# ScalarE's logarithm and exponential for the rows' standard deviation, moved behind the head's squares in a gated cross-attention kernel

## The chip, the cores and the metric

The kernel runs on one core of one Trainium2 chip. The metric is the device time of one execution in microseconds (us). A core has a matrix engine (TensorE, PE in the profile; its weight loads are PEld), a vector engine (VectorE, DVE), an activation engine (ScalarE, ACT), a general engine (GpSimd, POOL) and a queue that issues transfers (SyncE, SP). Each engine executes its own list of instructions strictly in the written order, and an instruction that waits for a semaphore holds back all that is behind it on its engine.

## The reference

There are 16 batch elements of 256 rows and 256 features, in float32. For each of them:

- the rows of `x` are normalised (mean and variance over the 256 features), which gives the queries; keys and values are the context;
- gates are computed from query, key and value; the running sum of the forget gate's log-sigmoid and a running maximum give a decay matrix `D = exp(log_D - max_log_D)`, lower triangular, for each of 4 heads of width 64;
- `C = (q k^T / 8) * D`; the row sum of `C` gives the normaliser `max(|sum C|, exp(-max_log_D))`; `h = C v / (normaliser + 1e-6)`;
- each head of `h` is normalised over its 64 features, scaled, multiplied by `tanh(g_xattn)` and added to `x`;
- the result's rows are normalised again, multiplied by the signs of a 256x256 weight and by `tanh(g_ffn)`, and added.

So there are two normalisations of rows, each of which needs `1 / sqrt(variance + 1e-5)` for each of the 256 rows, and one of heads. The kernel gets an inverse root as `exp(-0.5 * ln(v))`, two ScalarE instructions.

## The kernel before

One batch element has two blocks of 128 rows (`NBLK`), and two chunks of 128 features (`NCH`). All work is software-pipelined over a step counter `n`, and every engine's order is written out by hand. Steps 0 to 2 are unrolled; the loop `for n in range(3, B + 1)` stands on ScalarE at L734, on TensorE at L985, on VectorE at L530, on GpSimd at L328 and on SP at L253. In step `n` five batch elements are in work: queries and gates of `p = n + 8`, the first row normalisation of `n + 9`, the decay matrix of `n + 1`, scores of `n`, values and head normalisation of `n - 1` and `n - 2`, and the second row normalisation and last product of `n - 3`. From step 8 on there is no `p` and no `n + 9` any more.

Names that matter here:

- `row_rsqrt(e, first, second)` (L573 to L582): on ScalarE, the logarithm `lnv` and the exponential `rs` of the variances of the first normalisation of element `first` and the second of element `second`. In step `n` it is called with `first = n + 9` and `second = n - 3` (L754).
- `norm1(p)` (L351): VectorE applies `rs` to `x` and writes `xn` (two instructions at L355). In step `n` it is `norm1(n + 9)`, in steps 3 to 6 only. TensorE's `turn_x(p)` (L787) transposes `xn` in the next step, into `bank_x`.
- `final(n)` (L434): VectorE applies `rs` to the last product, one step after `row_rsqrt`.
- `copy_gates(p)` (L594): ScalarE copies the turned gates `G`. TensorE's `ffn(n - 3)` (L896 to L906) waits for it: `pe.wait_ge(gates_copied, min(n + 12, B))`, since both use `bank_f`.
- `decay_exp(n + 1, h)` (L622): two exponentials for head `h` of the next element; `mask` on GpSimd (L290) follows each pair of heads.
- `head_abs`, `squares`, `norm_square`, `head_rsqrt` of `n - 1` (L637 to L654): the head's normaliser and norm on ScalarE. `head_abs` waits for the last value product of the step, `values(n - 1, 3)`. On VectorE `head_max`, `head_squares` and `head_z` (L392 to L406) stand between them: `nmax` needs `absd`, `ssq` needs `sq`, `zed` needs `ssq` and `nsq`, and `head_rsqrt` needs `zed`.
- The gates' chain, for groups of elements, in steps `n` of which `chain(n, part)` is not None: `gate_bias` and `soft_forget` in steps 3, 7 and 9; `summed_gates`, `copy_a`, `running_max` (L377, writes `m_row`), `turn_cols` (L832, waits for `m_done`) in steps 4, 8 and 10; `copy_cols` (L611) at the head of the step after. On VectorE `running_max` stands behind `norm1(n + 9)` (L549, L551), and `head_max` behind both. `exp_floor` on ScalarE and `clamp_floor` on GpSimd stand in steps 5, 9 and 11.
- `bank_x`, one PSUM bank, is used in turn by `turn_x`, `turn2(n - 3)` (the transpose for the last product), `summed_gates` and `turn_cols`: each waits until ScalarE has copied out what the one before it left (`copy_qT`, `copy_x2T`, `copy_a`, `copy_cols`; `take_x`, L781).

TensorE's order in a step is

```
scores(n,0) turn_x(p) values(n-1,0) values(n-1,1) turn2(n-3) gates(p) values(n-1,2) [summed_gates]
scores(n,2) turn_gates(p) values(n-1,3) ffn(n-3) [turn_cols]
```

Of the kernel before, what the change touches and what calls it, by code (L numbers as in the profile page):

```python
# [7 lines left out]
B, S, H = 16, 256, 256  # L8
# [21 lines left out]
def build(nc, x, ctx, ctxT, consts_a, consts_b, out):  # L30
# [11 lines left out]
    with es:  # L42
# [99 lines left out]
        def place(n):  # L142

            g = [n < stop for _, stop in GROUPS].index(True)
            return g, NH * (n - GROUPS[g][0])
# [30 lines left out]
        def need(eng, s, count):  # L176
            if count > 0:
                eng.wait_ge(s, count)

        def has(n):  # L180
            return 0 <= n < B
# [5 lines left out]
        def chain(n, part):  # L187

            return {3: 2, 7: 3, 9: 4}.get(n - part)
# [377 lines left out]
        def _(act):  # L567
# [5 lines left out]
            def row_rsqrt(e, first, second):  # L573

                lo, hi = (0 if has(first) else 2), (4 if has(second) else 2)
                if has(first):
                    act.wait_ge(mv1_done, 2 * first + 2)
                if has(second):
                    act.wait_ge(mv2_done, 2 * second + 2)
                nc.scalar.activation(lnv[:, e, lo:hi], mve[:, e, lo:hi, 1], ACT.Ln, bias=LN_EPS).then_inc(lnv_done, 1)  # L580
                act.wait_ge(lnv_done, e + 1)
                nc.scalar.activation(rs[:, e, lo:hi], lnv[:, e, lo:hi], ACT.Exp, scale=-0.5).then_inc(rs_done, 1)  # L582

            def copy_qT(p):
                act.wait_ge(qT_done, p + 1)
                need(act, qk_done, 4 * (p - NQ + 1))
                nc.scalar.copy(QT[:, p % NQ].rearrange("p c s -> p (c s)"), ps_q(p)).then_inc(qT_copied, 1)  # L587

            def copy_rows(p):
                act.wait_ge(gates_done, p + 1)  # L590
                need(act, gates_turned, p - 1)
                nc.scalar.copy(rows[p % 2][:], ps_gate(p)[:, 0:S]).then_inc(rows_copied, 1)

            def copy_gates(p):  # L594
                act.wait_ge(gates_turned, p + 1)
                nc.scalar.copy(G[:, :, p, :], ps_gate(p)[:, S:S + NBLK * NG].rearrange("p (k g) -> p k g", k=NBLK)).then_inc(gates_copied, 1)

            def soft_forget(g):
                w = rows_of(g)
                act.wait_ge(gf_done, g + 1)  # L600
                nc.scalar.activation(gabs[:, g, :, 0:w], gf[:, g, :, 0:w], ACT.Abs).then_inc(gabs_done, 1)
                act.wait_ge(gabs_done, g + 1)
                nc.scalar.activation(gexp[:, g, :, 0:w], gabs[:, g, :, 0:w], ACT.Exp, scale=-1.0).then_inc(gexp_done, 1)
                act.wait_ge(gexp_done, g + 1)
                nc.scalar.activation(gln[:, g, :, 0:w], gexp[:, g, :, 0:w], ACT.Ln, bias=1.0).then_inc(gln_done, 1)

            def copy_a(g):
                act.wait_ge(a_done, g + 1)
                nc.scalar.copy(a_row[0:rows_of(g), g], ps_a(g)).then_inc(a_copied, 1)

            def copy_cols(g):  # L611
                act.wait_ge(cols_done, g + 1)
                nc.scalar.copy(cols[:, g].rearrange("p w k r -> p (w k) r")[:, :, 0:rows_of(g)], ps_cols(g)[:, :, 0:rows_of(g)]
                               ).then_inc(cols_copied, 1)

            def exp_floor(g):
                w = rows_of(g)
                act.wait_ge(maxd_done, g + 1)
                nc.scalar.activation(fexp[:, g, :, 0:w], maxd[:, g, :, 0:w], ACT.Exp, bias=math.log(SCALE), scale=-1.0
                                     ).then_inc(fexp_done, 1)  # L620

            def decay_exp(n, h):  # L622
                g, r = place(n)
                u, r = n % 3, r + h
                if h == 0:
                    act.wait_ge(cols_copied, g + 1)
                    need(act, num_done, n - 2)
                    if n >= 4:
                        act.wait_ge(m_in[n % 2], 16 * ((n - 4) // 2 + 1))
                if n < 4:  # L630
                    act.wait_ge(m_spread, 2 * n + h // 2 + 1)
                m = ps_m(n, h)[:, h % 2, :] if n < 4 else m_all[n % 2][:, h, :]
                nc.scalar.activation(D[u][:, h, 0:S], m, ACT.Exp, bias=cols[:, g, 0, 0, r:r + 1], scale=-1.0)  # L633
                nc.scalar.activation(D[u][:, h, S:DW], m[:, P:S], ACT.Exp, bias=cols[:, g, 0, 1, r:r + 1],  # L634
                                     scale=-1.0).then_inc(d_done, 1)

            def head_abs(n):  # L637
                act.wait_ge(num_done, n + 1)
                nc.scalar.activation(absd[:, n], ps_num[n % 2][:, :, :, DH], ACT.Abs).then_inc(absd_done, 1)  # L639

            def squares(n):
                need(act, ssq_done, n)
                nc.scalar.activation(sq[:], ps_num[n % 2][:, :, :, 0:DH], ACT.Square).then_inc(sq_done, 1)

            def norm_square(n):
                act.wait_ge(nmax_done, n + 1)
                nc.scalar.activation(nsq[:, n], nmax[:, n].rearrange("p k h -> p (k h)"), ACT.Square, bias=SCALE * EPS * KAPPA,
                                     scale=KAPPA).then_inc(nsq_done, 1)

            def head_rsqrt(n):  # L650
                act.wait_ge(zed_done, n + 1)
                nc.scalar.activation(lnz[:, n], zed[:, n], ACT.Ln).then_inc(lnz_done, 1)
                act.wait_ge(lnz_done, n + 1)
                nc.scalar.activation(hrs[:, n], lnz[:, n], ACT.Exp, scale=-0.5).then_inc(hrs_done, 1)  # L654

            def copy_x2T(n):
                act.wait_ge(x2T_done, n + 1)
                need(act, ffn_done, 2 * (n - 1))
                nc.scalar.copy(x2T[n % 2][:].rearrange("p c s -> p (c s)"), bank_x).then_inc(x2T_copied, 1)  # L659
# [74 lines left out]
            for n in range(3, B + 1):  # L734
                p = n + 8
                if chain(n - 1, 1) is not None:
                    copy_cols(chain(n - 1, 1))
                if n + 1 < B:
                    decay_exp(n + 1, 0)
                if has(p):  # L740
                    copy_qT(p)
                if n + 1 < B:
                    decay_exp(n + 1, 1)
                copy_x2T(n - 3)
                if has(p):
                    copy_rows(p)
                if n + 1 < B:
                    decay_exp(n + 1, 2)
                if chain(n, 0) is not None:
                    soft_forget(chain(n, 0))  # L750
                if chain(n, 1) is not None:
                    copy_a(chain(n, 1))
                if n < B:
                    row_rsqrt(n + 9, p + 1, n - 3)  # L754
                if has(p):
                    copy_gates(p)
                if n + 1 < B:
                    decay_exp(n + 1, 3)
                head_abs(n - 1)
                squares(n - 1)  # L760
                norm_square(n - 1)
                if chain(n, 2) is not None:
                    exp_floor(chain(n, 2))
                head_rsqrt(n - 1)
# [298 lines left out]
```

## Time and profile before

| | us |
|---|---|
| three runs, median (lowest to highest) | 190.62 (190.12 to 191.93) |
| the profiled execution's own time | 190.05 |
| its span | 188.3 |
| PE busy | 166.2 (88% of the span) |
| DVE busy | 130.1 (69%) |
| ACT busy | 105.3 (56%) |
| POOL busy | 77.2 (41%) |

The span is what the profiler saw between the first and the last instruction; the rest of the time lies around it. The granted TensorE clock was 0.955 of full speed over the span. Times in the rows further down count from the span's start.

### The profile page before, as it was taken

To read this page: it belongs to the slowest core of one execution; us is meant where nothing else is said; L and a number is where in the kernel's file an instruction comes from. 1 tells how busy PE (TensorE), PEld (TensorE's weight loads), DVE (VectorE), ACT (ScalarE), POOL (GpSimd) and SP (SyncE) were. 2 spreads that over 40 slices of the span, in tenths; PEclk is the share of its full clock that TensorE was granted. 3 is DMA by queue.
4 is the path that set the end of the run, shared out by engine and by line. 5 is a ranking of instruction groups with operands and counts; after the bars stand their busy time and mean duration, and the time that the engine had idled before them with its cause. 6 is when DMAs were issued, how large, how long until landed. Compare 5 with 4: busy or idle time off the path is not lost.

```text
span 188.3 us, 3703 instructions
## 1 busy us (share of the span) xinstructions
PE 166.2 (88%) x1202; PEld 133.4 (71%) x1202; DVE 130.1 (69%) x363; ACT 105.3 (56%) x360; POOL 77.2 (41%) x91
## 2 busy tenths in 40 slices
PE   7796998976997899999999799977999999999084
PEld 6464666755786667878888588864898889898063
DVE  0958559428528848787887467964799798796932
ACT  2465495633457556486865776366667767343310
POOL 3024045304234635245657361846194474355000
PEclk9999999995799969999999999996999999999969
DMA  5999960001880002548555152715151341011013
GB/s 174 354 349 362 348 197 0 3 0 49 282 284 5 0 0 100 185 128 226 159 164 176 50 155 71 183 41 171 58 164 57 117 167 59 2 56 56 0 56 111
DMA packets 19706, 24.11 MB, mean 128 GB/s; under 512 B 1332, under 2 KB 18024, under 8 KB 19688
## 3 DMA queue, kind: packets, MB, share of 16 engines
q1 hardware_dynamic: 18456, 22.67, 38.4%
q10 hardware_dynamic: 1232, 1.22, 2.1%
q8 instruction: 9, 0.15, 0.3%
q14 instruction: 9, 0.07, 0.1%
HBM read 19.64 MB, written 4.25 MB: 127 GB/s over the span
## 4 chain that ended last, share of the span: by engine, by line
PE 71%; DVE 13%; ACT 8%; issue 5%; DMA 2%; POOL 0%; DVEq 0%; ACTq 0%; POOLq 0%
PE bank_f L904 14%; PE bank_a L872 13%; PE bank_n L885 8%; PE bank_x L776 7%; PE bank_n L887 7%; PE bank_n L886 7%; PE bank_f L805 4%; PE bank_n L857 3%; DVE xn L355 2%; PE bank_f L812 2%; DMA X<-in_x 2%; ACT QT L587 2%; DVE bst L346 1%; ACT D L634 1%; PE bank_x L826 1%
## 5 line engine op out<-in xcount | busy, mean ns | idle before, releaser
L390 DVE TENSOR_TENSOR D<-bank_a,D 128x384 f32<-128x384 f32 x64 | 32.6, 551 | 25.4 <-PE bank_a L872 20.6
L290 POOL TENSOR_SCALAR_AFFINE_SELECT D<-D 128x512 f32<-128x512 f32 x32 | 20.6, 642 | 55.0 <-ACT D L634 55.0
L904 PE MATMUL bank_f<-w_ffn,x2T 128*128 128x256 f32 x124 | 33.5, 418 | 7.7 <-DVE X L439 4.7
L904 PEld LDWEIGHTS bank_f<-w_ffn,x2T 128*128 128x128 f32 x124 | 24.1, 205 | 11.5 <-issue 7.5
L872 PE MATMUL bank_a<-QT,KT 64*128 64x256 f32 (+1 forms) x256 | 30.7, 360 | 0.3 <-DVE D L390 0.3
L872 PEld LDWEIGHTS bank_a<-QT,KT 64*128 64x128 f32 x256 | 22.9, 193 | 8.2 <-issue 4.7
L281 POOL TENSOR_TENSOR V<-ctx_in,G 128x512 f32<-128x512 f32 x16 | 16.7, 1041 | 29.2 <-DMA ctx_in<-in_ctx 29.2
L885 PE MATMUL bank_n<-V,D 128*128 128x65 f32 x128 | 25.3, 280 | 0.0
L887 PE MATMUL bank_n<-V,D 128*128 128x65 f32 x128 | 25.0, 277 | 0.0
L886 PE MATMUL bank_n<-V,D 128*128 128x65 f32 x128 | 25.0, 277 | 0.0
L633 ACT ACTIVATE D<-m_all,cols 128x256 f32<-128x256 f32 x48 | 24.1, 502 | 0.1
L885 PEld LDWEIGHTS bank_n<-V,D 128*128 128x128 f32 x128 | 19.7, 192 | 5.5 <-issue 3.3
L296 POOL TENSOR_TENSOR hsc<-hn,scale_g 128x512 f32<-128x512 f32 x15 | 19.1, 1270 | 9.0 <-DVE hn L411 9.0
L886 PEld LDWEIGHTS bank_n<-V,D 128*128 128x128 f32 x128 | 19.7, 194 | 0.0
L887 PEld LDWEIGHTS bank_n<-V,D 128*128 128x128 f32 x128 | 19.7, 194 | 0.0
L301 POOL TENSOR_TENSOR X<-hsc,X 128x512 f32<-128x512 f32 x15 | 19.0, 1270 | 1.2
L634 ACT ACTIVATE D<-m_all,cols 128x128 f32<-128x128 f32 x48 | 18.6, 388 | 0.0
L659 ACT COPY x2T<-bank_x 128x512 f32<-128x512 f32 x16 | 9.3, 583 | 14.7 <-PE bank_x L776 14.6
L355 DVE TENSOR_SCALAR xn<-X,mve,rs 128x256 f32<-128x256 f32 x32 | 14.2, 485 | 3.5 <-ACT rs L582 3.5
L439 DVE SCALAR_TENSOR_TENSOR X<-bank_f,rs,X 128x256 f32<-128x256 f32 x31 | 13.5, 475 | 4.5 <-PE bank_f L904 4.4
L346 DVE BATCH_NORM_STATS2 bst<-X 128x6 f32<-128x256 f32 x32 | 11.9, 413 | 4.5 <-DMA X<-in_x 4.4
L396 DVE SCALAR_TENSOR_TENSOR nmax<-absd,floor 128x8 f32<-128x8 f32 x16 | 5.7, 357 | 11.3 <-ACT absd L639 10.9
(105 smaller groups left out, 268.2 us busy)
## 6 DMA issues: line engine op xcount, KB each, us to landing
m_all<-m_scratch SPq DMA_DIRECT2D x12, 512.0 KB, 4.3
X<-in_x SPq DMA_DIRECT2D x16, 256.0 KB, 7.5
ctx_in<-in_ctx SPq DMA_DIRECT2D x16, 256.0 KB, 6.6
out<-X SPq DMA_DIRECT2D x15, 256.0 KB, 2.3
KT<-in_ctxT SPq DMA_DIRECT2D x12, 256.0 KB, 7.7
KT<-in_ctxT ACTq DMA_DIRECT2D x4, 256.0 KB, 6.4
cb<-in_cb SPq DMA_DIRECT2D x1, 448.0 KB, 7.6
out<-X SPq DMA_DIRECT2D x2, 128.0 KB, 1.7
```

What stands on the lines that cost most here:

```text
L290: nc.gpsimd.affine_select(out=diag, in_=diag, compare_op=ALU.is_ge, fill=0.0, base=0, pattern=[[0, 4], [1, P]], channel_multiplier=-1).the ...
L296: nc.gpsimd.tensor_tensor(hsc[:], hn[:].rearrange("p k h d -> p k (h d)"), scale_g[:].unsqueeze(1).to_broadcast([P, NBLK, H]), ALU.mult).t ...
L301: nc.gpsimd.tensor_tensor(X[:, n], hsc[:], X[:, n], ALU.add).then_inc(x2_done, 1)
L355: nc.vector.tensor_scalar(xn[p % 2][:, k, :], X[:, p, k, :], mve[:, p, k, 0:1], rs[:, p, k:k + 1], ALU.subtract, ALU.mult).then_inc(xn_don ...
L390: nc.vector.tensor_tensor(D[n % 3][:, h, 0:DW], bank_a[h % 2][:, 0:DW], D[n % 3][:, h, 0:DW], ALU.mult).then_inc(c_done, 1)
L633: nc.scalar.activation(D[u][:, h, 0:S], m, ACT.Exp, bias=cols[:, g, 0, 0, r:r + 1], scale=-1.0)
L634: nc.scalar.activation(D[u][:, h, S:DW], m[:, P:S], ACT.Exp, bias=cols[:, g, 0, 1, r:r + 1], scale=-1.0).then_inc(d_done, 1)
L872: last = nc.tensor.matmul(bank_a[v][:, lo:hi], KT[r, n % NK, h // 2, blk * P:(blk + 1) * P], QT[r, n % NQ, h // 2, blk * P:S], start=True, ...
L885: nc.tensor.matmul(ps_num[n % 2][:, 0, h, :], D[u][:, h, 0:P], V1[:, n, 0, h, :], start=True, stop=True)
L886: nc.tensor.matmul(ps_num[n % 2][:, 1, h, :], D[u][:, h, P:S], V1[:, n, 0, h, :], start=True, stop=False)
L887: last = nc.tensor.matmul(ps_num[n % 2][:, 1, h, :], D[u][:, h, S:DW], V1[:, n, 1, h, :], start=False, stop=True)
L904: last = nc.tensor.matmul(ps_ffn(n, k), x2T[n % 2][:, c, k * P:(k + 1) * P], w_ffn[:, c, :], start=(c == 0), stop=(c == NCH - 1))
```

## The change

In ScalarE's list for each step from the third on, `row_rsqrt(n + 9, p + 1, n - 3)` moves from before `copy_gates(p)` to behind `squares(n - 1)`. Nothing is added and nothing is taken away.

```diff
--- before.py
+++ after.py
@@ -750,14 +750,14 @@
                     soft_forget(chain(n, 0))
                 if chain(n, 1) is not None:
                     copy_a(chain(n, 1))
-                if n < B:
-                    row_rsqrt(n + 9, p + 1, n - 3)
                 if has(p):
                     copy_gates(p)
                 if n + 1 < B:
                     decay_exp(n + 1, 3)
                 head_abs(n - 1)
                 squares(n - 1)
+                if n < B:
+                    row_rsqrt(n + 9, p + 1, n - 3)
                 norm_square(n - 1)
                 if chain(n, 2) is not None:
                     exp_floor(chain(n, 2))
```

## Rows read from the trace of the kernel before

**Rows 1.** The page's chain of work that ended last, shares of the span.
```profile
PE 71%; DVE 13%; ACT 8%; issue 5%; DMA 2%; POOL 0%; DVEq 0%; ACTq 0%; POOLq 0%
```

**Rows 2.** Busy time by stretch, step 11's time: us, then busy us of each engine, clock, DMA.
```profile
148.40:155.20 6.80, 6.80 (x53) 5.93 (x52) 5.66 (x15) 5.04 (x16) 3.76 (x4) 1.00 0.35 116
```

**Rows 3.** Timeline, step 3: start us, us, engine, line, operation, tiles, [idle before <- releaser].
```profile
65.77 0.19 ACT L580 ACTIVATE lnv<-mve 128x4 f32<-128x4 f32 x1
65.99 0.21 ACT L582 ACTIVATE rs<-lnv 128x4 f32<-128x4 f32 x1
66.10 0.16 ACT L596 COPY G<-bank_f 128x24 f32<-128x24 f32 x1
66.23 0.73 DVE L355 TENSOR_SCALAR xn<-X,mve,rs 128x256 f32<-128x256 f32 x2 [1.05 <-ACT rs L582]
66.36 3.61 PE L904 MATMUL bank_f<-w_ffn,x2T 128*128 128x256 f32 x8 [1.18 <-issue]
66.92 0.59 ACT L643 ACTIVATE sq<-bank_n 128x512 f32<-128x512 f32 x1
67.39 0.21 ACT L647 ACTIVATE nsq<-nmax 128x8 f32<-128x8 f32 x1
```

**Rows 4.** Timeline, step 4, ScalarE, VectorE and TensorE.
```profile
77.99 0.59 ACT L643 ACTIVATE sq<-bank_n 128x512 f32<-128x512 f32 x1
80.66 0.19 ACT L613 COPY cols<-bank_x 128x64 f32<-128x64 f32 x1
77.54 0.73 DVE L355 TENSOR_SCALAR xn<-X,mve,rs 128x256 f32<-128x256 f32 x2
78.19 1.15 DVE L377 TENSOR_TENSOR_SCAN m_row<-a_row,zeros 16x256 f32<-16x256 f32 x1
79.26 0.13 DVE L396 SCALAR_TENSOR_TENSOR nmax<-absd,floor 128x8 f32<-128x8 f32 x1
80.10 0.17 DVE L406 SCALAR_TENSOR_TENSOR zed<-ssq,nsq 128x8 f32<-128x8 f32 x1
79.55 0.29 PE L840 MATMUL bank_x<-ca,a_row 16*128 16x16 f32 x2
81.00 0.63 PE L776 MATMUL bank_x<-ca,xn 128*128 128x128 f32 x4 [0.18 <-ACT cols L613]
```

**Rows 5.** Timeline, step 8's running maximum, the same operation in a later step.
```profile
113.49 0.91 DVE L377 TENSOR_TENSOR_SCAN m_row<-a_row,zeros 16x256 f32<-16x256 f32 x1
```

**Rows 6.** Timeline, step 5 and the start of step 6.
```profile
87.00 0.60 ACT L643 ACTIVATE sq<-bank_n 128x512 f32<-128x512 f32 x1
86.89 1.07 DVE L355 TENSOR_SCALAR xn<-X,mve,rs 128x256 f32<-128x256 f32 x2
91.19 0.61 PE L776 MATMUL bank_x<-ca,X 128*128 128x128 f32 x4
```

**Rows 7.** Timeline, step 7, TensorE's last product.
```profile
104.91 1.97 PE L904 MATMUL bank_f<-w_ffn,x2T 128*128 128x256 f32 x8 [1.17 <-issue]
```

**Rows 8.** Timeline, the end of step 9 and the head of step 10.
```profile
124.48 0.28 POOL L305 TENSOR_SCALAR floor<-fexp 128x32 f32<-128x32 f32 x1
124.73 1.04 POOL L281 TENSOR_TENSOR V<-ctx_in,G 128x512 f32<-128x512 f32 x1
124.21 0.69 DVE L401 TENSOR_REDUCE ssq<-sq 128x8 f32<-128x512 f32 x1 [0.32 <-ACT sq L643]
125.01 0.78 DVE L406 SCALAR_TENSOR_TENSOR zed<-ssq,nsq 128x8 f32<-128x8 f32 x1
126.18 0.49 ACT L633 ACTIVATE D<-m_all,cols 128x256 f32<-128x256 f32 x1
127.56 0.56 ACT L659 COPY x2T<-bank_x 128x512 f32<-128x512 f32 x1
128.27 1.01 PE L826 MATMUL bank_x<-cb,logf 128*4 128x256 f32 x2 [2.56 <-ACT x2T L659]
```

**Rows 9.** Busy time by stretch of one us, around the pauses of steps 3 and 7 (columns as above).
```profile
66.00:67.00 1.00, 0.64 (x2) 0.58 (x3) 0.73 (x2) 1.00 (x6) 0.00 (x0) 0.76 0.00 0
104.00:105.00 1.00, 0.09 (x1) 0.12 (x2) 0.00 (x0) 0.94 (x6) 0.00 (x0) 1.00 0.22 76
```

## The prediction

> **What bounds the kernel.** I read the chain of waits first: 71% of the span is TensorE work [rows 1], so a microsecond counts only where TensorE stands still. Then the busy time by stretch: in step 11, as in the other late steps, TensorE is busy 6.80 of 6.80 us [rows 2]. Nothing that ScalarE does earlier or later by some tenths shows there. So I went through the timeline of ScalarE, VectorE and TensorE side by side in steps 3 to 9, where TensorE's row carries an idle time, and asked at each what ended it. There are four such places: the last product of steps 3 and 7, which starts after 1.18 and 1.17 us of idle [rows 3, 7]; the head of step 5, 0.18 us behind `copy_cols` [rows 4]; and the head of step 10, 2.56 us behind `copy_x2T` [rows 8]. The moved pair lies on, or close by, the way to each.
>
> **The pair.** Logarithm at 65.77, exponential at 65.99 for 0.21, next instruction at 66.10 [rows 3]. In ScalarE's list the pair takes 0.33 us (65.77 to 66.10), and its result is there 0.43 us after its start. Behind the squares the pair starts 0.47 us after them (66.92 to 67.39, the next instruction's start [rows 3]), so `rs` is ready 0.47 + 0.43 = 0.90 us after the squares start. It issues no transfer, and no queue of SP or GpSimd is passed.
>
> **Gain in steps 3 and 7.** `ffn` waits for `copy_gates`, which stands right behind the pair. In step 3 the copy starts at 66.10 and the product at 66.36 [rows 3], 0.26 later; without the pair in front the copy starts at 65.77. That is 0.33 us earlier, on TensorE's path. Step 7 has the same order and the same pause [rows 7]. Sum of both: -0.66 us. In steps 4, 5 and 6 `copy_gates` waits for TensorE's own turn of the gates, and TensorE has no pause before `ffn`: nothing to gain.
>
> **Loss in step 4.** The first half of `rs` is what `norm1(13)` waits for, and behind `norm1` on VectorE stand `running_max(2)`, `head_max`, `head_squares` and `head_z`. Before, `norm1` started at 77.54, as soon as VectorE had finished the decays. Now it can't start before 77.99 + 0.90 + 0.03 = 78.92 (0.03 is from the end of `rs` to `xn` in step 3, 66.20 to 66.23 [rows 3, 4]). From there: `xn` 0.65 (77.54 to 78.19), the scan 0.84, and nmax to zed 0.84 (79.26 to 80.10), all [rows 4] but the scan: there it took 1.15 and 1.07 to the next start, while in step 8 it took 0.91 [rows 5], 0.24 less, and I take 1.07 - 0.24 = 0.83. Then zed to `copy_cols` 0.56 (80.10 to 80.66), and `copy_cols` to `turn_x` 0.34 (80.66 to 81.00) [rows 4]. The sum is 78.92 + 0.65 + 0.83 + 0.84 + 0.56 + 0.34 = 82.14 instead of 81.00: +1.14 us. The stop comes in two pieces: `turn_cols`, which was at 79.55, needs the scan's result at about 78.92 + 0.65 + 0.91 = 80.48, hence some 0.95 us; then the rest of `copy_cols`, less what turn and scores have used. Bounds: +0.9 if the scan is as much shorter again, +1.4 if it takes its 1.15.
>
> **Loss in steps 5 and 6.** Here the same delay has no scan in it. Squares start at 87.00 [rows 6], so `norm1(14)` starts at 87.93 instead of 86.89; zed starts at 87.93 + 0.65 + 0.84 = 89.42, the first decay exponential of step 6 at 89.98 (0.56 as above), `copy_qT(14)` 0.69 later (half of 126.18 to 127.56, two such pairs [rows 8]) at 90.67, and ends 0.59 later at 91.26. `turn2` on TensorE wants the bank: it follows a copy's end by 0.15 (127.56 + 0.56 = 128.12 to 128.27 [rows 8]), so it starts at 91.41, not 91.19 [rows 6]: +0.22. Step 6 has the same distances: +0.22 again. `turn_x(14)` itself is not late, since `xn` is there at about 88.6. Bounds for the two together: 0 (if VectorE's two instructions run free of each other's neighbours; the 1.07 in rows 6 shows what they take when not) to +0.9. I take +0.44.
>
> **Step 3's own `norm1(12)`** goes from 66.23 to 66.92 - 0.33 + 0.90 + 0.03 = 67.52, but TensorE is busy with the slow `ffn` for 3.61 us [rows 3], which is the cover; `turn_x(12)` comes after it. If that cover went (a product of 1.97 as in [rows 7]), the late `copy_qT(12)` would hold `turn2` instead and eat most of the 1.64 us. I count zero.
>
> **Step 9.** TensorE's 2.56 us end with `copy_x2T`, behind two pairs of decay exponentials, behind `head_rsqrt`, which waits for zed, 125.01 for 0.78 [rows 8]. The pair no longer stands before `decay_exp(10, 3)`, so squares and ssq come 0.33 earlier: ssq from 123.88 to 124.57, zed ready at 124.68. But zed's 0.78 (0.17 elsewhere [rows 4]) ends at 125.79, with GpSimd's V at 124.73 + 1.04 = 125.77. GpSimd's floor follows `exp_floor`, which the move leaves where it was, so floor and V stay. By the row, zed ends with V and the gain is 0; I take that, as zed at 124.68 falls inside floor (124.48 to 124.76) and V follows at once.
>
> The Trainium skill (SBUF — State Buffer, section "SBUF: two separate sides") states that VectorE's operations with two SBUF inputs and GpSimd's share a port pair that whoever starts first holds for a whole instruction; a zed that slips in front of V would then run free, and the sum would be 0.86 us lower. The trace agrees so far that this zed ended within 0.02 us of V.
>
> **Later steps.** From step 10 on the second half of `rs` is used only one step later and TensorE is full [rows 2]: 0. The pair fills ScalarE's wait for nmax there.
>
> **Sum.** -0.66 + 1.14 + 0.44 + 0 + 0 = +0.92 us. Against the profiled execution's 190.05 that is 190.97; the median of the runs lies 0.57 above that execution, so against it I forecast 190.62 + 0.92 = 191.5.
>
> **Rivals.**
>
> *Zed first (step 9).* Zed gets in after floor, at 124.76, and ends at 124.93 instead of 125.79: -0.86, passed on to `copy_x2T`. For it: the two are ready within 0.05 us. Against: the row. 191.54 - 0.86 = 190.7. Chance 0.20.
>
> *The clock falls in step 4 (slower).* The granted clock went from 1.0 to half in step 3, after 1.18 us of idle (0.76 in that stretch, between the levels of 2.4 and 1.2 GHz), and stayed at 1.0 in step 7, after 1.17 [rows 9]. The new pause of step 4, some 0.95 and then about 0.4 us with little but two tiny transposes and one set of scores between, is longer than either. A fall costs what `ffn` lost in step 3: 3.61 - 1.97 = 1.64 [rows 3, 7]. It decides where the clock falls before `ffn` of step 5 is done. Against it: the pauses of steps 3 and 7 were alike and went different ways, so it is not sure. 191.5 + 1.6 = 193.1. Chance 0.20.
>
> *Only the gains.* The wait of `norm1` is covered (if VectorE reaches it late, or `turn_cols` isn't reached so early), so steps 3 and 7 give -0.66, step 9 up to -0.86, and an avoided fall of the clock in step 3 up to -1.64 more: 190.0 down to 187.5, most likely 189.5. Against it: the scan stands behind `norm1` in VectorE's written order, and TensorE reached `turn_cols` only 0.2 us after the scan. Chance 0.12.
>
> *Nothing moves.* The pair is 0.33 us; if the pauses of steps 3 and 7 are ended by something else than `copy_gates` (the row says only "issue") and the losses are taken up by idle time, the time stays 190.6. Chance 0.08.
>
> **Numbers.** My forecast has 0.40, with its own range 190.7 to 192.3. About 1% is what a measurement of this kernel tells from no change: under 188.7 and over 192.5. Slower: all of the clock case and 0.04 of mine, 0.24. Faster: half of "only the gains", 0.06, and 0.01 for what I have not seen: 0.07. Same: 0.69. The range that holds 8 in 10 leaves out the far half of the clock case and the far half of the gains: 189.7 to 193.2.
>
> **What would show it.** In the profile after: `ffn` of step 3 and of step 7 start 0.9 us behind the last value product instead of 1.2; VectorE's `xn` row in steps 3 to 6 carries an idle time released by `rs`, about 1.4 us in step 4; TensorE's `turn_cols` row in step 4 carries an idle time released by `m_row`; zed of step 9 is either as long as before or 0.17. I am wrong if `turn_cols` of step 4 has no pause, or if the granted clock in steps 4 and 5 is below 1.0.

## The result and the profile after

The changed kernel takes 187.93 us (median of 22 runs, 186.58 to 191.49) against 190.63 us (22 runs, 188.88 to 195.55). The ratio is 0.9884 with a 95% interval of 0.9854 to 0.9914: 1.2% faster, some 2.2 us. I had forecast 191.5 us and no change. All ratios here compare only executions within 1.5% of their own kernel's fastest, since most of the rest ran at a lower granted clock; so the plain medians, which take in all executions, can lie further apart (2.7 us here).

The profiled execution took 186.6 us, its span is 184.9 us (before: 188.3). It is one of the shortest of the changed kernel, where the 190.05 us of before is near the median of its kernel; so the two spans differ by more than the 2.2 us. The first view is TensorE's timeline, cut to the rows that carry an idle time, from step 3 to the head of step 10. The columns are those of [rows 3].

```profile
65.17 1.96 PE L904 MATMUL bank_f<-w_ffn,x2T 128*128 128x256 f32 x8 [0.84 <-issue]
70.74 0.63 PE L776 MATMUL bank_x<-ca,X 128*128 128x128 f32 x4 [0.73 <-ACT QT L587]
78.59 0.26 PE L840 MATMUL bank_x<-ca,a_row 16*128 16x16 f32 x2 [0.76 <-issue]
80.15 0.63 PE L776 MATMUL bank_x<-ca,xn 128*128 128x128 f32 x4 [0.32 <-ACT cols L613]
104.27 1.97 PE L904 MATMUL bank_f<-w_ffn,x2T 128*128 128x256 f32 x8 [0.84 <-issue]
126.40 0.59 PE L826 MATMUL bank_x<-cb,logf 128*4 128x256 f32 x2 [1.33 <-ACT x2T L659]
```

Three pauses are shorter than in [rows 3, 7, 8]: 0.84 for 1.18, 0.84 for 1.17, and 1.33 for 2.56 us. Three are new or longer: `turn2` behind the queries' copy (0.73), `turn_cols` behind the running maximum (0.76), and the head of step 5 (0.32 for 0.18). And the product of step 3 takes 1.96 us where it took 3.61: the clock did not fall.

The end of step 9, all engines; the answers of before are in [rows 8].

```profile
122.82 0.20 ACT L580 ACTIVATE lnv<-mve 128x2 f32<-128x2 f32 x1
123.05 0.20 ACT L582 ACTIVATE rs<-lnv 128x2 f32<-128x2 f32 x1
123.75 0.17 DVE L406 SCALAR_TENSOR_TENSOR zed<-ssq,nsq 128x8 f32<-128x8 f32 x1
123.84 1.02 DVE L369 SCALAR_TENSOR_TENSOR logf<-gf,gln 128x8 f32<-128x8 f32 x1
123.55 0.28 POOL L305 TENSOR_SCALAR floor<-fexp 128x32 f32<-128x32 f32 x1 [0.41 <-ACT fexp L619]
123.80 1.04 POOL L281 TENSOR_TENSOR V<-ctx_in,G 128x512 f32<-128x512 f32 x1
125.69 0.56 ACT L659 COPY x2T<-bank_x 128x512 f32<-128x512 f32 x1
```

Zed started 0.05 us before V and took 0.17 us, not 0.78. It is `logf`, one instruction behind, that now ends with V (124.86 and 124.84), and TensorE doesn't wait for that.

The clock before and after, busy time by stretch (columns of [rows 2]; the column behind the five engines is the granted clock). First the kernel before, then the changed one.

```profile
66.00:70.00 4.00, 3.64 (x10) 2.48 (x10) 2.12 (x6) 2.71 (x11) 1.64 (x2) 0.57 0.00 0
128.00:132.00 4.00, 3.73 (x18) 2.16 (x19) 1.20 (x6) 2.19 (x8) 2.92 (x3) 0.58 0.66 200
```

```profile
66.00:70.00 4.00, 3.92 (x30) 3.15 (x28) 3.22 (x9) 1.80 (x8) 1.54 (x2) 1.00 0.00 0
70.00:81.00 11.00, 9.19 (x73) 7.14 (x73) 7.40 (x22) 6.65 (x23) 3.77 (x4) 1.00 0.45 146
128.00:132.00 4.00, 4.00 (x32) 3.31 (x30) 3.15 (x7) 2.12 (x9) 2.77 (x3) 1.00 0.53 162
```

Before, the clock stood near half (1.2 GHz instead of 2.4) behind the pauses of steps 3 and 10; after, it stood at 1.00 behind both, and in step 4 with its new pauses too (70 to 81 us).

**Where the 3.4 us of the two spans went.** Three landmarks on TensorE cut them: the transpose in front of the loop (`turn_x(11)`, L776), the summed gates of step 10 (L826), and the last but one product, `ffn(14)` (L904, at 178.89 and 175.56).

| stretch | before | after | difference |
|---|---|---|---|
| start to `turn_x(11)` | 59.33 | 58.47 | -0.86 |
| to the summed gates of step 10 | 68.94 | 67.93 | -1.01 |
| to the last but one product | 50.62 | 49.16 | -1.46 |
| to the end | 9.41 | 9.34 | -0.07 |

The first stretch holds none of the changed code; there the clock was low for a shorter time (in the profiled executions it was low somewhere between 42 and 50 us in both). The third has one pause, 4.68 us long at its end and alike in both kernels; its whole difference lies between the summed gates and the next product (4.21 and 2.75 us), behind the pause of step 10, where the clock of before was low. Only the second can hold the order itself, and of its -1.01 the product of step 3 alone is 1.65. So the order by itself looked like a loss of 0.6 us. That is what I set out to test.

### The profile page after: what moved, and what is told of

It reads as the page before. It is cut to its first block, busy times and chain, and to the rows that moved or that the text cites. A ratio compares the mean times of both kernels' runs of the same rounds, so it can differ in the third digit from the quotient of the medians.

```text
span 184.9 us, 3703 instructions
## 1 busy us (share of the span) xinstructions
PE 162.6 (88%) x1202; PEld 131.0 (71%) x1202; DVE 130.5 (71%) x363; ACT 104.3 (56%) x360; POOL 77.4 (42%) x91
## 4 chain that ended last, share of the span: by engine, by line
PE 67%; DVE 12%; ACT 11%; issue 5%; DMA 2%; POOL 0%; SPq 0%; DVEq 0%; ACTq 0%; POOLq 0%
PE bank_f L904 12%; PE bank_a L872 12%; PE bank_n L885 8%; PE bank_x L776 7%; PE bank_n L887 7%; PE bank_n L886 7%; PE bank_f L805 4%; PE bank_n L857 3%; DVE xn L355 2%; DMA X<-in_x 2%; PE bank_f L812 2%; ACT D L634 2%; ACT D L633 2%; ACT QT L587 2%; DVE ssq L401 2%
## 5 line engine op out<-in xcount | busy, mean ns | idle before, releaser
L904 PE MATMUL bank_f<-w_ffn,x2T 128*128 128x256 f32 x124 | 31.9, 402 | 7.1 <-DVE X L439 4.7
L904 PEld LDWEIGHTS bank_f<-w_ffn,x2T 128*128 128x128 f32 x124 | 23.4, 199 | 10.5 <-issue 6.8
L872 PE MATMUL bank_a<-QT,KT 64*128 64x256 f32 (+1 forms) x256 | 29.6, 349 | 0.3 <-DVE D L390 0.3
L872 PEld LDWEIGHTS bank_a<-QT,KT 64*128 64x128 f32 x256 | 22.0, 186 | 7.4 <-issue 4.2
L396 DVE SCALAR_TENSOR_TENSOR nmax<-absd,floor 128x8 f32<-128x8 f32 x16 | 6.3, 394 | 10.2 <-ACT absd L639 10.2
```

Source lines behind the costliest of these rows:

```text
L872: last = nc.tensor.matmul(bank_a[v][:, lo:hi], KT[r, n % NK, h // 2, blk * P:(blk + 1) * P], QT[r, n % NQ, h // 2, blk * P:S], start=True, ...
L904: last = nc.tensor.matmul(ps_ffn(n, k), x2T[n % 2][:, c, k * P:(k + 1) * P], w_ffn[:, c, :], start=(c == 0), stop=(c == NCH - 1))
```

## The experiments

The theories, as they were put at first: **A**, the gain is step 9 (zed ahead of V) and the clock it spares; **B**, the gain is the earlier copy of the gates in steps 3 and 7. Later, **C**: at a clock that is held up the order is worth next to nothing; **D**: the order is worth 2 us by itself. There are twelve runs of eleven kernels; one kernel, the kernel before with zeros, ran twice. All are edits of the kernel before; ratios are against the kernel before on the same chip.

### The parts of the move

The edit is the condition of the two places of the call:

```diff
-                if n < B:
+                if n < B and not (n == 9):
                     row_rsqrt(n + 9, p + 1, n - 3)
 ...
                 squares(n - 1)
+                if n < B and n == 9:
+                    row_rsqrt(n + 9, p + 1, n - 3)
```

and `n in (3, 7)`, `n in (4, 5, 6)` or `n not in (4, 5, 6)` in its place.

> The pair stands behind the squares in step 9 alone; all other steps are as in the kernel before. Theory A (the gain is step 9: zed gets in front of GpSimd's V, and the shorter pause spares a fall of the clock): zed of step 9 takes 0.17 us instead of 0.78, TensorE's pause at the head of step 10 is about 1.3 us instead of 2.56, and the time is 1.2 us shorter, up to 2.5 us where the clock then stays at its higher level. Theory B (the gain is the earlier copy of the gates in steps 3 and 7): within 0.4 us of the kernel before.

Measured: ratio 0.9931 (0.9876 to 0.9987), about -1.3 us. The head of step 10 in this kernel's timelines:

```profile
124.14 0.17 DVE L406 SCALAR_TENSOR_TENSOR zed<-ssq,nsq 128x8 f32<-128x8 f32 x1
126.79 0.59 PE L828 MATMUL bank_x<-cb,logf 128*4 128x256 f32 x2 [1.56 <-ACT x2T L659]
```

One step alone shortens the pause by 1.00 us. A's range from 1.2 us holds. Theory B's "within 0.4 us" doesn't fit the trace; the interval of the time alone, which ends at -0.25 us, would still leave room for it. In the profiled execution the clock fell in step 3 as before and stayed up in step 10.

> The pair stands behind the squares in steps 3 and 7 alone. Theory A: 0.3 us shorter in step 7 and 0.3 to 0.6 us in step 3 (0.34 at the product of step 3, then a wait of turn2 for the late copy of the queries eats what a higher clock gives), in all 0.6 to 1.0 us shorter. Theory B: 2 us shorter or more, nearly all that the change gives.

Measured: 0.9941 (0.9904 to 0.9977), about -1.1 us; pauses of 0.84 us in both steps, and 2.47 us with a zed of 0.78 in step 10. The clock fell all the same in step 3 in the profiled execution (a product of 3.62 us), and in step 10 too. A's upper end, not B's 2 us. Both parts are real, and neither is the whole.

> The pair stands behind the squares in steps 4, 5 and 6 alone. If the losses of the prediction are real: turn_cols of step 4 waits 0.8 to 1.0 us, the head of step 5 0.3 us, and the time is 1.0 to 1.6 us longer. If the rest of the kernel takes the delay up: within 0.4 us of the kernel before.

Measured: 1.0231 (1.0163 to 1.0299), +4.4 us, three times what I expected; by the medians of all executions, 194.48 and 192.33, it is +2.2 us. Its pauses:

```profile
79.90 0.26 PE L842 MATMUL bank_x<-ca,a_row 16*128 16x16 f32 x2 [0.76 <-issue]
81.45 0.63 PE L778 MATMUL bank_x<-ca,xn 128*128 128x128 f32 x4 [0.32 <-ACT cols L613]
101.45 0.63 PE L778 MATMUL bank_x<-ca,X 128*128 128x128 f32 x4 [0.92 <-ACT QT L587]
106.74 3.13 PE L906 MATMUL bank_f<-w_ffn,x2T 128*128 128x256 f32 x8 [1.17 <-issue]
```

The first two are those of the changed kernel. The third is not: `turn2` of step 6 waits 0.92 us, and behind the next pause the product of step 7 runs at the lower clock (3.13 us). What holds the queries' copy back is again zed against V, now in step 6. VectorE and GpSimd there:

```profile
98.65 1.01 DVE L406 SCALAR_TENSOR_TENSOR zed<-ssq,nsq 128x8 f32<-128x8 f32 x1
98.60 1.04 POOL L281 TENSOR_TENSOR V<-ctx_in,G 128x512 f32<-128x512 f32 x1 [1.61 <-DMA ctx_in<-in_ctx]
```

V starts when its transfer lands, here 0.05 us before zed, and zed ends with it (99.66 and 99.64). In the changed kernel this zed came 0.39 us ahead of V, by the same two views of it:

```profile
97.35 0.17 DVE L406 SCALAR_TENSOR_TENSOR zed<-ssq,nsq 128x8 f32<-128x8 f32 x1
97.74 1.04 POOL L281 TENSOR_TENSOR V<-ctx_in,G 128x512 f32<-128x512 f32 x1 [2.05 <-DMA ctx_in<-in_ctx]
```

> The pair stands behind the squares in step 3 and from step 7 on, and in its old place in steps 4, 5 and 6. If the parts add up, this is 1.0 to 1.5 us shorter than the changed kernel (187.9), so 186.4 to 186.9. If steps 4 to 6 cost nothing, it equals the changed kernel.

Measured: 0.9861 (0.9811 to 0.9911), 186.95 us against 187.93 of the changed kernel. The medians are 1.0 us apart, as expected, but the two were not timed side by side, and their intervals overlap.

### Zed and V

In step 10 alone, GpSimd centres V behind the mask instead of before it:

```diff
-                if n + 4 < B:
+                if n + 4 < B and n != 10:
                     centre_v(n + 4)
                 if n + 1 < B:
                     mask(n + 1, 0)
+                if n == 10:
+                    centre_v(n + 4)
```

> ScalarE as in the kernel before. On GpSimd, in step 10 alone, the centring of V stands behind the mask of element 11's first two heads instead of before it, so that V can't start while VectorE's zed of step 9 waits. If V is what stretched that zed: zed takes 0.17 us instead of 0.78, the pause at the head of step 10 is 1.9 to 2.0 us instead of 2.56, and the time is 0.6 us shorter, more where the clock then does not fall. If zed is long for another reason: it stays at 0.78 and nothing changes.

Measured: 0.9891 (0.9808 to 0.9974), resting on three of its twelve executions; the medians of all are 191.02 and 192.22 us. In the timelines

```profile
125.75 0.17 DVE L408 SCALAR_TENSOR_TENSOR zed<-ssq,nsq 128x8 f32<-128x8 f32 x1
128.39 0.59 PE L830 MATMUL bank_x<-cb,logf 128*4 128x256 f32 x2 [1.91 <-ACT x2T L661]
```

With ScalarE untouched, zed is at 0.17 and the pause at 1.91 (2.56 - 0.65). V is what stretched it. The rest of step 9's gain comes from two more things. One is the pair's 0.33 us out of the way of the squares. The other is a second meeting of VectorE and GpSimd: `gf`, the first operation of the gates' bias in step 9, which ScalarE waits for ahead of all this. It starts inside GpSimd's addition to `X` and ends 0.02 us behind it. Before, then in the changed kernel:

```profile
120.68 1.21 DVE L362 TENSOR_TENSOR gf<-G,ca 128x8 f32<-128x8 f32 x1
120.61 1.26 POOL L301 TENSOR_TENSOR X<-hsc,X 128x512 f32<-128x512 f32 x1
```

```profile
120.04 0.92 DVE L362 TENSOR_TENSOR gf<-G,ca 128x8 f32<-128x8 f32 x1
119.67 1.27 POOL L301 TENSOR_TENSOR X<-hsc,X 128x512 f32<-128x512 f32 x1
```

These three parts, 0.61 for a free zed, 0.33 for the pair and 1.21 less the length of `gf`, give the pause of every kernel without zeros from the 2.56 us of before, within 0.01 us: 1.91 here (`gf` 1.17), 1.56 with step 9 alone (1.15), 2.47 with steps 3 and 7 (1.11), 2.46 with steps 4 to 6 (1.11), 1.33 in the changed kernel (0.92), 1.32 with all but steps 4 to 6 (0.90), 1.29 with the pair behind the gates (0.88), which comes below.

### The clock

The kernel before, with products of zeros into bank space that nobody reads at the time. The `n` of `ffn` is the step less 3, so its 0 and 4 are steps 3 and 7:

```diff
+            def stay_warm(dst, count):
+                for _ in range(count):
+                    nc.tensor.matmul(dst, warm_in[:, 0:P], warm_in[:, 0:252], start=True, stop=True)
 ...
                 pe.wait_ge(x2T_copied, n + 1)
+                if n in (0, 4):
+                    stay_warm(bank_x[:, 0:252], 2)
                 pe.wait_ge(gates_copied, min(n + 12, B))
 ...
                 values(n - 1, 2)
+                if n == 10:
+                    stay_warm(bank_n[1][:, 1, 260:512], 5)
                 if chain(n, 1) is not None:
```

> The kernel before, with products of zeros into bank space that nobody reads put into TensorE's pauses: two (0.9 us) before the last product of steps 3 and 7, five (2.1 us) before the summed gates of step 10. No wait is shortened. If the falls of the clock cost what the prediction's rival said (1.6 us each): the clock stays at its higher level behind these pauses, and the time is 1.5 to 3 us shorter. If falls cost nothing because other engines hold TensorE then: within 0.5 us.

Measured: 0.9832 (0.9759 to 0.9904), 186.57 us. Steps 3 and 10 in it:

```profile
65.66 1.99 PE L913 MATMUL bank_f<-w_ffn,x2T 128*128 128x256 f32 x8 [0.22 <-ACT G L596]
122.61 0.78 DVE L406 SCALAR_TENSOR_TENSOR zed<-ssq,nsq 128x8 f32<-128x8 f32 x1
125.87 0.59 PE L828 MATMUL bank_x<-cb,logf 128*4 128x256 f32 x2 [0.32 <-ACT x2T L659]
```

No instruction of the kernel moved and no wait was cut (zed is at 0.78 as ever), and yet it is 3.2 us faster, as much as the change or more. So the clock behind these three pauses costs some 3 us beside the 4.91 us (1.18 + 1.17 + 2.56) of their length.

The profiled executions of all runs, those that come below among them, show where it fell:

| pause | clock fell behind it | clock stayed up |
|---|---|---|
| step 3, 1.18 us | before, step 9 alone, steps 4 to 6, V later | none |
| step 3, 0.84 us | steps 3 and 7 | changed, all but 4 to 6, pair behind the gates |
| step 7, 1.17 us | steps 4 to 6 | before, step 9 alone, V later |
| step 10, 1.91 to 2.56 us | before, steps 3 and 7, steps 4 to 6, V later | none |
| step 10, 1.29 to 1.56 us | none | changed, step 9 alone, all but 4 to 6, pair behind the gates |
| steps 3, 7 and 10, with zeros | none | all six runs |

The run with zeros also names, now, what the "issue" of [rows 3] was: `copy_gates`.

> In steps 3 and 7 the pair stands right behind the copy of the gates instead of behind the squares, in steps 4 to 6 in its old place, from step 8 on behind the squares. If turn2's wait of 0.73 us in step 4 comes from the late normalisation: it is gone, the product of step 3 still starts 0.84 us behind its forerunner, and the time is 0.4 to 0.7 us under that of the kernel with all but steps 4 to 6 moved. If it comes from elsewhere: the same time as that kernel.

```diff
                 if has(p):
                     copy_gates(p)
+                if n in (3, 7):
+                    row_rsqrt(n + 9, p + 1, n - 3)
```

(steps 4 to 6 as before, from step 8 on behind the squares). Measured: 0.9849 (0.9762 to 0.9936), 187.89 us; the wait of `turn2` in step 4 is gone and the pauses of 0.84 and 1.29 us stay. In the time the hoped 0.4 to 0.7 us can't be seen: its executions had a lower clock (0.954 to 0.972) than those of the kernel with all but steps 4 to 6 moved (0.963 to 0.972), which ran on another chip. From `turn_x(11)` to the summed gates it takes 125.57 - 60.19 = 65.38 us, the other 126.41 - 59.95 = 66.46: there the 1.1 us are.

> All but steps 4 to 6 moved, and products of zeros in TensorE's remaining pauses: one before the last product of steps 3 and 7, two before the summed gates of step 10. The shorter pauses left the clock up in most executions, so the products are worth less than in the kernel before: 0 to 1 us shorter than without them. If they delay real work by more than they save: longer by up to 0.4 us.

Measured: 0.9784 (0.9713 to 0.9854), 186.11 us, against 0.9861 and 186.95 us without the zeros: 0.8 us by the medians, within what was expected, though the two were timed on different chips and the two ratios' intervals overlap.

### The order at a clock that is held up

Four kernels on one chip, all with zeros.

> The kernel before with the products of zeros once more, so that the next three can be set against it on one chip: again 2.5 to 3.5 us shorter than the kernel before (0.983).

Measured: 0.9797 (0.9718 to 0.9877), 187.37 us.

> The changed kernel with products of zeros in its pauses: one before the last product of steps 3 and 7, one before turn_cols of step 4, two before the summed gates of step 10. Theory C (at a clock that is held up the order itself is worth next to nothing: -0.34, -0.34 and -1.2 us in steps 3, 7 and 9 against +0.7, +0.9 and +0.5 in the copies of step 4, its turn_cols and steps 5 and 6): within 0.6 us of the kernel before with products of zeros. Theory D (the order is worth 2 us by itself): 1.5 to 2.5 us under it.

The edit is the change, one product of zeros in front of the products of steps 3 and 7, two before the summed gates, and

```diff
                 pe.wait_ge(a_copied, g + 1)
+                if g == 2:
+                    stay_warm(bank_x[:, 0:252], 1)
                 pe.wait_ge(m_done, g + 1)
```

Measured: 0.9935 (0.9891 to 0.9979), 189.27 us. That is 1.0% over the kernel before with zeros by the medians (187.37), 1.4% by the two ratios. Theory D falls: with zeros the changed order is no gain but a loss. Theory C said within 0.6 us; the profiled executions are 0.6 us apart in span (186.0 and 185.4), the medians 1.9. The clock was not held alike in the two: 0.955 to 0.973 here, 0.972 to 0.982 there. Among the executions at 0.972 and 0.973 (six and four) the means are 188.8 and 187.5 us, 1.3 apart. The rest is open: in this kernel's trace zed of step 6 starts 0.04 us before V, so a landing a little sooner would make it lose, as it did above, but I have the trace of one execution only.

```profile
98.70 0.17 DVE L406 SCALAR_TENSOR_TENSOR zed<-ssq,nsq 128x8 f32<-128x8 f32 x1
98.74 1.04 POOL L281 TENSOR_TENSOR V<-ctx_in,G 128x512 f32<-128x512 f32 x1 [1.71 <-DMA ctx_in<-in_ctx]
```

> The pair behind the squares in step 9 alone, with products of zeros (two in steps 3 and 7, two in step 10). By the pause of step 10 it should be 0.9 to 1.2 us under the kernel before with products of zeros. If step 9 gave its time only through the clock: the same as that kernel.

Measured: 0.9731 (0.966 to 0.9802), 185.54 us: 1.8 us under the kernel before with zeros, 0.9 of it in the stretch below. The fastest kernel of the study: by the medians 2.4 us under the changed one, which was not timed beside it, and against the kernel before 0.9731 where that has 0.9884.

> The pair right behind the copy of the gates in steps 3 and 7, in its old place in steps 4 to 6, behind the squares from step 8 on, with products of zeros (one in steps 3 and 7, two in step 10). If the parts add up at a held clock: -0.34, -0.34 and -1.2 us, so 1.6 to 2.0 us under the kernel before with products of zeros, the shortest of all, at 184 to 185 us.

Measured: 0.9773 (0.9655 to 0.989), 187.78 us. A miss in time. In the stretch it is 1.93 us shorter, as worked out, and its profiled execution lost that at the end: the last but one product took 3.75 us, not 3.41 as in the kernel before with zeros, and the two halves of the last took 2.07 and 1.87, not 1.13 and 1.03. Why the clock stayed low there for longer isn't settled.

**One stretch for all.** From the start of `turn_x(11)` to the start of the summed gates of step 10, in each profiled execution; where a product of step 3 or 7 ran at the lower clock, its excess over 1.97 us is taken off.

| kernel | from, to | length | less clock | against 67.28 |
|---|---|---|---|---|
| before, zeros | 58.67, 125.87 | 67.20 | 67.20 | -0.08 |
| before, zeros (again) | 59.59, 126.87 | 67.28 | 67.28 | 0 |
| before | 59.33, 128.27 | 68.94 | 67.30 | 0.0 |
| changed | 58.47, 126.40 | 67.93 | 67.93 | +0.65 |
| changed, zeros | 59.80, 127.73 | 67.93 | 67.93 | +0.65 |
| step 9 alone | 58.87, 126.79 | 67.92 | 66.45 | -0.83 |
| step 9 alone, zeros | 58.88, 125.24 | 66.36 | 66.36 | -0.92 |
| steps 3 and 7 alone | 58.53, 126.72 | 68.19 | 66.54 | -0.74 |
| steps 4 to 6 alone | 58.87, 131.63 | 72.76 | 70.32 | +3.04 |
| V later | 60.12, 128.39 | 68.27 | 66.78 | -0.50 |
| all but 4 to 6 | 59.95, 126.41 | 66.46 | 66.46 | -0.82 |
| the same, zeros | 60.00, 126.54 | 66.54 | 66.54 | -0.74 |
| pair behind the gates | 60.19, 125.57 | 65.38 | 65.38 | -1.90 |
| pair behind the gates, zeros | 59.64, 124.99 | 65.35 | 65.35 | -1.93 |

The column is free of the clock outside the stretch and repeats to 0.1 us. By it the order of the change costs 0.65 us, and everything that the change gained came through the clock. Two rows need care. With steps 3 and 7 alone the slow product of step 3 covered the late copy of the queries (`turn2` has no wait there), so its -0.74 holds only at the lower clock. And the +3.04 of steps 4 to 6 alone is more than its three waits explain.

The many executions that weren't traced bear the column out in part. At a mean clock of 0.981 or 0.982 the changed kernel took 186.58 to 186.81 us (5 executions, mean 186.7), the kernel before with zeros 185.92 to 186.44 (5, mean 186.2): the changed order is 0.5 us longer. At 0.972 and 0.973 the means are 188.1 (8) and 187.3 (6). Against the kernel before without zeros it goes both ways: 191.1 (4) and 190.2 (11) at 0.954 and 0.955, but 188.3 (5) and 189.4 (13) at 0.963 and 0.964. The mean clock doesn't say in which stretch it was low, so this alone would not settle it.

## Why the prediction was wrong

**The pair, and steps 3 and 7: right.** The product starts 0.84 us behind its forerunner instead of 1.18 and 1.17: 0.34 and 0.33 forecast 0.33 each.

**Step 4: mechanism right, term too big.** `norm1` waits for `rs` (1.32 us idle; I had said about 1.4), `turn_cols` waits for the maximum, `copy_cols` comes late. Forecast +1.14, measured 0.76 + 0.32 - 0.18 = +0.90. The scan is the difference. Its 1.15 [rows 4] and 0.91 [rows 5] were both taken inside a mask of GpSimd (78.16 for 0.63, 113.23 for 0.64), each ending 0.53 to 0.55 us behind it; starting later, the scan of step 4 missed the mask:

```profile
77.82 0.67 DVE L377 TENSOR_TENSOR_SCAN m_row<-a_row,zeros 16x256 f32<-16x256 f32 x1
```

Taking the scan's time from step 8 took over GpSimd's part in it.

**Steps 5 and 6: right.** From `turn_x` to `turn2` it is 2.03 and 2.02 us (88.57 to 90.60, 97.29 to 99.31) instead of 1.78 twice: +0.49, forecast +0.44.

**Step 3's own `norm1(12)`: the zero was wrong.** Like the zero of step 9 below, this was a term set to nothing. I named the cover (the slow product) and what would come if it went. It went, and the late queries held `turn2`:

```profile
66.68 1.33 DVE L355 TENSOR_SCALAR xn<-X,mve,rs 128x256 f32<-128x256 f32 x2 [2.36 <-ACT rs L582]
70.04 0.56 ACT L587 COPY QT<-bank_x 128x512 f32<-128x512 f32 x1
```

Of the delay, 0.60 us is `xn` itself: 1.33 us, not 0.73, where it met GpSimd's V (66.50 for 1.04), as it did in all five runs with the pair behind the squares in step 3; in none of the others did it. With the turn of `xn` itself a little late, this costs about 1.0 us: the kernel without the moves of steps 4 to 6 takes 14.06 us from the product of step 3 to the head of step 5 (66.65 to 80.71), the kernel before with zeros 13.02 (66.58 to 79.60).

**Step 9: the failing step, first part.** I took 0 by the row of before and gave "zed first" 0.20. It was zed first, in every kernel in which the pair stood behind the squares in step 9. The pause shrank by 1.23, not by the rival's 0.86: 0.61 for zed, 0.33 for the pair and 0.29 for the shorter `gf`, which I had not looked at. My working had put zed at 0.05 us before V and then let floor block it. In the changed kernel zed started at 123.75, 0.08 us before the end of floor (123.55 to 123.83), and took its 0.17.

The Trainium skill (SBUF — State Buffer, section "SBUF: two separate sides") has it that of a GpSimd operation and a VectorE operation with two SBUF inputs whoever starts first keeps the shared ports. The traces of V agree on both sides: zed 0.05 ahead takes 0.17; zed 0.05, 0.28 and 0.64 us behind takes 1.01, 0.78 and 0.42, each time to within 0.02 us of V's end. The 0.08 us of floor say nothing against it: VectorE's short operations keep their usual 0.15 to 0.18 us behind V as well when they start only 0.06 us before its end (`logf`, 125.71 for 0.15 in the kernel before, where V ends at 125.77). So my error was to count the last hundredths of floor as a block.

**The clock: the failing step, second part, and the larger.** In the sum the clock stands at nothing. I read it as a danger of the new pause in step 4, and an avoided fall in step 3 only as a part of "only the gains", with a chance of 0.12; the fall behind the pause of step 10 I did not use anywhere. In step 4 the clock did not fall; its two pieces, 0.76 and 0.32, were each shorter than the 1.17 of step 7 that had stood. The two pauses behind which the clock of before had fallen were in my rows, with their prices (3.61 against 1.97, and the stretch from 128.27), and the change made both shorter. The 22 executions of the changed kernel had a mean clock of 0.955 to 0.982; those of the kernel before, 58 executions beside the experiments, 0.929 to 0.964. On average each level costs about 1.4 us (before: 189.5 around 0.964, 192.2 at 0.946, 195.1 at 0.929).

So the sum of the order, +0.65 where I had +0.92, came out near by luck, by two errors against each other: the terms as measured are -0.34 - 0.33 + 0.90 + 0.49 + 1.04 (step 3's copy) - 1.23 (step 9) = +0.53. What it left out, some 3 us of clock (the 2.2 us gained and the 0.65 lost by the order), gave the result its sign. That 187.93 lies in the range of "only the gains" is luck too: its condition, that the wait of `norm1` is covered, did not hold (1.32 us idle in step 4). And neither of my two signs of being wrong came: `turn_cols` of step 4 has its pause, and the clock stayed at 1.00 in steps 4 and 5.

## What to carry to other kernels

Where TensorE bounds a kernel as it does this one, a pause of a microsecond or more is to be priced twice: its length, and the work that runs at half the clock behind it in some executions. Look which pauses of the trace of before had a fall behind them; shortening one of these can be worth more than the time cut from it, and products of zeros in it are an easy test (here -3.2 us without moving anything). And where a short VectorE operation ends together with a GpSimd operation, look which would start first after the edit: 0.05 us decided here over 0.61 to 0.84 us.

## What the runs showed of the hardware

- The same kernel, executed again, differs by up to 6.7 us (188.88 to 195.55) on one core, and the mean granted clock goes with it, in levels: 0.964, 0.955, 0.946, 0.938, 0.929.
- Two pauses of equal length (1.18 and 1.17 us) had a clock of half and of full speed behind them in one execution; with steps 4 to 6 moved it was behind the 1.17 us of step 7 that it fell (a product of 3.13 us).
- Behind the pause of step 10 the clock fell in the profiled executions with 1.91, 2.46, 2.47 and 2.56 us, and not in those with 1.29, 1.32, 1.33 and 1.56 us, nor in the six runs with products of zeros.
- A scan over 16x256 took 0.67 us with GpSimd idle, and 0.91 and 1.15 us when it started inside a mask of GpSimd, ending 0.53 and 0.55 us behind it. Zed, eight columns and two SBUF inputs, took 0.17, 0.42, 0.78 and 1.01 us, the three longer ones each ending within 0.02 us of GpSimd's V.
